# Four causal taps computed out of PSUM, two row normalisations on ScalarE, and new slots for the users of one PSUM bank

## The diff under test

The buffer pad is gone. ScalarE now writes the last tap with the bias from PSUM (fb) straight into zz, in place of a copy of fb into pad, and VectorE adds the other three taps with fb, shifted by 1 to 3 tokens, as their source; two of them stand in one piece of the schedule and one in the next. TensorE waits for these taps before it writes fb again, and the second half of a front chunk comes 4 pieces after the first, not 2. Both row normalisations of the attention part move from one tensor_scalar on VectorE to an activation on ScalarE, for which VectorE first works out minus mean times rstd (128x1). The slots of the front, of dt, of B and of keys and values, and the pieces of the attention, are renumbered.

```diff
...
     CT = 32
     FF = w1_d.shape[0]
     FC = FF // P
-    PAD = TAPS - 1
     BG = 4
-    N_CONSTS_V = 8
+    N_CONSTS_V = 7
     NP = NS // 2
     LN_EPS = 1e-5
     Q_EPS = 1e-8
...
         xT = sb("xT", [P, 2, KM, TOK])
         ctxT = sb("ctxT", [P, KM, TOK])
         xres = sb("xres", [P, B, DM])
-        pad = sb("pad", [P, B, PAD + L])
         zz = sb("zz", [P, 2, TOK])
         sg = sb("sg", [P, 2, TOK])
         xg = sb("xg", [P, 2, C, 2, TOK])
...
         mv = [sb(f"mv{i}", [P, 2]) for i in range(2)]
         lv = [sb(f"lv{i}", [P, 1]) for i in range(2)]
         rs = [sb(f"rs{i}", [P, 1]) for i in range(2)]
+        nm = [sb(f"nm{i}", [P, 1]) for i in range(2)]
         x1 = sb("x1", [P, DM])
         x1b = sb("x1b", [P, 2, DM])
         x1T = sb("x1T", [P, KM, L])
...
         kv_full = sem("kv_full")
         bp_full = sem("bp_full")
         dtp_full = sem("dtp_full")
-        x_copied = sem("x_copied")
+        tap_done = sem("tap_done")
         res_copied = sem("res_copied")
         kv_copied = sem("kv_copied")
         b_copied = sem("b_copied")
...
         ln_mv = [sem("ln1_mv"), sem("ln2_mv")]
         ln_lv = [sem("ln1_lv"), sem("ln2_lv")]
         ln_rs = [sem("ln1_rs"), sem("ln2_rs")]
+        ln_nm = [sem("ln1_nm"), sem("ln2_nm")]
         x1_done = sem("x1_done")
         x1b_done = sem("x1b_done")
         x1T_full = sem("x1T_full")
...
 
             return SUMS * (C * t.t + c) + sum(1 if k in PAIRED else min(n - 2 * k, 2)
                                               for k in range((n + 1) // 2))
-        FRONT_AT = (7, 16, 25, 34)
+        FRONT_AT = (7, 17, 28, 39)
+        RES = 4
         FRONT_PIECES = 11
-        KV_AT = {0: 0, 14: 1, 47: 2, 50: 3}
-        DT_AT = (53, 2, 20, 38)
+        KV_AT = {0: 0, 15: 1, 46: 2, 52: 3}
+        DT_AT = (54, 2, 23, 34)
         DT_PIECES = 6
-        B_AT = 45
+        B_AT = 50
         ATT_AT = (3, 19, 35, 51)
-        ATT_PIECES = 38
+        ATT_PIECES = 40
 
 
 
 
         WOUT, RES1 = (3, 5, 7, 13), (4, 6, 8, 14)
-        STATS1, RS1, X1, X1_BIAS, X1T, X1T_COPY, Q, Q_COPY = 6, 7, 8, 9, 9, 10, 11, 12
-        SCORES, MAXIMA, EXPS = (13, 16, 19, 22), (14, 17, 20, 23), (15, 18, 21, 24)
-        PT_FULL, PT_COPY, VALUES, OT_COPY = (16, 19, 22, 25), (17, 20, 23, 26), (18, 21, 24, 27), (19, 22, 25, 28)
-        OQ, ON, ONT, ONT_COPY, WO, RES2, RS2, X2 = 29, 30, 31, 32, 33, 34, 35, 37
+        STATS1, RS1, NM1, X1, X1_BIAS, X1T, X1T_COPY, Q, Q_COPY = 6, 7, 8, 9, 10, 10, 11, 12, 13
+        SCORES, MAXIMA, EXPS = (14, 17, 20, 23), (15, 18, 21, 24), (16, 19, 22, 25)
+        PT_FULL, PT_COPY, VALUES, OT_COPY = (17, 20, 23, 26), (18, 21, 24, 27), (19, 22, 25, 28), (20, 23, 26, 29)
+        OQ, ON, ONT, ONT_COPY, WO, RES2, RS2, NM2, X2, X2_MAX = 30, 31, 32, 33, 34, 35, 36, 37, 38, 39
 
         def front_buffers(f, chunk):
 
...
                 z, sigmoid = front_buffers(f, chunk)
                 if piece == 1:
                     act.wait_ge(xp_full, j + 1)
-                    act.wait_ge(conv_step, TAPS * j)
-                    nc.scalar.copy(pad[:, :, PAD:], fb[:, :].rearrange("p (b l) -> p b l", b=B)).then_inc(x_copied, 1)
-                if piece == 3:
-                    act.wait_ge(rp_full, j + 1)
                     used = buffers_used(f, chunk)
                     if used is not None:
                         act.wait_ge(xg_done, used)
+                    nc.scalar.activation(z[:, 0, :], fb[:, :], ACT.Identity, bias=cb[:, chunk:chunk + 1],
+                                         scale=cw[:, chunk, TAPS - 1:TAPS]).then_inc(tap_done, 1)
+                if piece == RES + 1:
+                    act.wait_ge(rp_full, j + 1)
                     nc.scalar.copy(z[:, 1, :], fb[:, :]).then_inc(res_copied, 1)
                 if piece == 6:
                     act.wait_ge(res_copied, j + 1)
-                    act.wait_ge(conv_step, TAPS * j + TAPS)
+                    act.wait_ge(conv_step, (TAPS - 1) * (j + 1))
                     nc.scalar.activation(sigmoid, z, ACT.Exp, scale=-1.0).then_inc(sg_exp, 1)
                 if piece == 8:
                     act.wait_ge(sg_cut, j + 1)
...
                 act.wait_ge(ln_lv[which], i + 1)
                 nc.scalar.activation(rs[which][:, :], lv[which][:, :], ACT.Exp, scale=-0.5).then_inc(ln_rs[which], 1)
 
+            def normed(which, i, dst, row, done):
+                act.wait_ge(ln_nm[which], i + 1)
+                nc.scalar.activation(dst, row, ACT.Identity, bias=nm[which][:, :], scale=rs[which][:, :])\
+                    .then_inc(done, 1)
+
             def exps(i, g):
                 act.wait_ge(max_done, NG * i + g + 1)
 
...
                 i = B * a.t + b
                 if n == RS1:
                     norm(0, i)
+                if n == X1:
+                    if b or not is_first(a):
+                        act.wait_ge(x1b_done, i)
+                        act.wait_ge(x1T_full, i)
+                    normed(0, i, x1[:, :], r1[:, b, :], x1_done)
+                if n == X2:
+                    if b >= 2:
+                        act.wait_ge(x2_stored[b % 2], 16 * (2 * a.t + b // 2))
+                    elif not is_first(a):
+                        act.wait_ge(x2_stored[b % 2], 16 * (2 * a.t))
+                    if b >= 2 or not is_first(a):
+                        act.wait_ge(mx_done, i - 1)
+                    normed(1, i, x2[:, b % 2, :], r2[:, b % 2, :], x2_done)
                 if n == X1T_COPY:
                     act.wait_ge(x1T_full, i + 1)
                     nc.scalar.copy(x1T[:, :, :], ab[:, 0:KM * L].rearrange("p (k l) -> p k l", k=KM))\
...
                 dve.wait_ge(f_link, links[0])
 
             nc.vector.memset(eps[:, :], LN_EPS).then_inc(consts_v, 1)
-            nc.vector.memset(pad[:, :, 0:PAD], 0.0).then_inc(consts_v, 1)
             nc.vector.memset(mxs[:, B:B + 1], 0.0).then_inc(consts_v, 1)
             nc.vector.memset(ob[:, 0:L], 0.0).then_inc(consts_v, 1)
             nc.vector.memset(Va[:, :, :, :, :], 1.0).then_inc(consts_v, 1)
...
             def front(f, chunk, piece):
                 j = C * f.t + chunk
                 z, sigmoid = front_buffers(f, chunk)
-                if 2 <= piece < 2 + TAPS:
-                    tap = TAPS + 1 - piece
-                    if piece == 2:
-                        dve.wait_ge(x_copied, j + 1)
-                        used = buffers_used(f, chunk)
-                        if used is not None:
-                            dve.wait_ge(xg_done, used)
-                    else:
-                        dve.wait_ge(conv_step, TAPS * j + piece - 2)
-                    acc = z[:, 0, :].rearrange("p (b l) -> p b l", b=B)
-                    src = pad[:, :, tap:tap + L]
-                    if piece == 2:
-                        ins = nc.vector.tensor_scalar(acc, src, cw[:, chunk, tap:tap + 1], cb[:, chunk:chunk + 1],
-                                                      ALU.mult, ALU.add)
-                    else:
-                        ins = nc.vector.scalar_tensor_tensor(acc, src, cw[:, chunk, tap:tap + 1], acc,
-                                                             ALU.mult, ALU.add)
-                    ins.then_inc(conv_step, 1)
+                if piece in (2, 3):
+                    for back in ((1, 2) if piece == 2 else (3,)):
+                        if back == 1:
+                            dve.wait_ge(tap_done, j + 1)
+                        else:
+                            dve.wait_ge(conv_step, (TAPS - 1) * j + back - 1)
+                        acc = z[:, 0, :].rearrange("p (b l) -> p b l", b=B)[:, :, back:]
+                        src = fb[:, :].rearrange("p (b l) -> p b l", b=B)[:, :, 0:L - back]
+                        nc.vector.scalar_tensor_tensor(acc, src, cw[:, chunk, TAPS - 1 - back:TAPS - back], acc,
+                                                       ALU.mult, ALU.add).then_inc(conv_step, 1)
                 if piece == 7:
                     dve.wait_ge(sg_exp, j + 1)
                     nc.vector.tensor_scalar(sigmoid, sigmoid, BIG, 0.0, ALU.min, ALU.max).then_inc(sg_cut, 1)
...
                 dve.wait_ge(ln_stats[which], value)
                 nc.vector.bn_aggr(mv[which][:, :], st[which][:, :]).then_inc(ln_mv[which], 1)
 
-            def normed(which, i, dst, row, done):
+            def minus_mean(which, i):
                 dve.wait_ge(ln_rs[which], i + 1)
-                nc.vector.tensor_scalar(dst, row, mv[which][:, 0:1], rs[which][:, :], ALU.subtract, ALU.mult)\
-                    .then_inc(done, 1)
+                nc.vector.scalar_tensor_tensor(nm[which][:, :], mv[which][:, 0:1], -1.0, rs[which][:, :],
+                                               ALU.mult, ALU.mult).then_inc(ln_nm[which], 1)
 
             def attention(a, b, n):
                 i = B * a.t + b
...
                     if b == 0:
                         dve.wait_ge(r1_done, B * a.t + 1)
                     norm(0, r1[:, b, :])
```

(25 more changed lines are left out.)

## What the kernel has to compute

```python
def _layernorm(x):                          # over the 256 features
    return (x - mean(x)) / sqrt(var(x) + 1e-5)
# state-space block
x_ssm, res = split(x @ W_in.T)              # 512 + 512 channels
x_ssm = silu(conv(x_ssm, W_conv, 4 taps, causal, per channel) + b_conv)
B = x_ssm @ W_x.T[:, 16:32];  dt = softplus(x_ssm @ W_dt.T + b_dt)
h = exp(dt * A) * h + dt * B * x_ssm        # 16 states per channel, along the tokens
y = (h.sum(-1) + D * x_ssm) * silu(res)
x = _layernorm(x + y @ W_out.T)
# cross attention, 16 heads of 16
x = _layernorm(x + softmax(mask(q @ k.T / 4)) @ v @ w_o + b_o)
# feed-forward, activations and weights rounded to 8 bit levels, scales from global maxima
x = _layernorm(x + quant_linear(relu(quant_linear(x, w1, b1)), w2, b2))
```

## Where the time went without the edit

| | |
|---|---|
| time, median of 3 (lowest to highest) | 1517.26 us (1514.56 to 1524.19) |
| profiled execution: its own time, its span | 1523.62 us, 1521.8 us |
| TensorE matmul busy | 1247.1 us (82%) |
| VectorE busy | 1205.9 us (79%), 1614 instructions |
| ScalarE busy | 898.0 us (59%), 1966 instructions |
| GpSimd busy | 1042.8 us (69%), 788 instructions |
| scans on VectorE, L1035 | 512, 608.5 us, 1208 ns each |
| drives on GpSimd, L636 | 512, 674.2 us, 1329 ns each |

### Its profile

How to read it: one execution, slowest core, us unless ns; L and a number is a source line. 1 busy time by engine, 2 the same in 40 slices (tenths; PEclk the granted TensorE clock), 3 DMA queues, 4 the chain that set the end, 5 groups by cost and what they waited for, 6 DMA issues and landing times. The chain is left out here.

```text
span 1521.8 us, 18744 instructions
## 1 busy us (share of the span) xinstructions
PE 1247.1 (82%) x4962; PEld 608.2 (40%) x4962; DVE 1205.9 (79%) x1614; ACT 898.0 (59%) x1966; POOL 1042.8 (69%) x788
## 2 busy tenths in 40 slices
PE   5676888989898988989888988898899888658785
PEld 1232253445334543444334533453345435433243
DVE  4488679878987899769978887888888885537898
ACT  4355447666666566546666566656665674646565
POOL 3599979877887788767977787778877780000154
PEclk9788899999989998999999999999999999987999
DMA  5300400021001300130013001200031003000011
GB/s 161 125 1 0 145 2 4 9 91 77 7 8 50 116 6 6 50 118 8 8 50 118 8 8 50 104 8 7 16 138 63 8 9 113 28 11 14 1 42 70
DMA packets 49589, 70.64 MB, mean 46 GB/s; under 512 B 12624, under 2 KB 40144, under 8 KB 45392
## 3 DMA queue, kind: packets, MB, share of 16 engines
q1 hardware_dynamic: 49488, 69.46, 13.3%
HBM read 56.58 MB, written 8.65 MB: 43 GB/s over the span
## 5 line engine op out<-in xcount | busy, mean ns | idle before, releaser
L636 POOL TENSOR_TENSOR u<-v,Bb 128x512 f32<-128x512 f32 x512 | 674.2, 1329 | 212.4 <-DVE he L1035 186.8
L1035 DVE TENSOR_TENSOR_SCAN he<-bank,u 128x512 f32<-128x512 f32 x512 | 608.5, 1208 | 46.9 <-ACT bank L783 30.9
L783 ACT ACTIVATE bank<-dt,A 128x508 f32<-128x508 f32 x512 | 351.6, 690 | 160.4 <-DVE he L1035 155.6
L1337 PE MATMUL bank<-he,identf 128*128 128x512 f32 x512 | 270.5, 655 | 3.3 <-DVE he L1035 3.3
L1332 PE MATMUL bank<-he,identf 128*128 128x512 f32 x256 | 152.6, 680 | 118.5 <-POOL he L640 105.1
L799 ACT ACTIVATE Pr<-bank,nmax 128x128 f32<-128x128 f32 x512 | 145.3, 367 | 99.4 <-DVE nmax L1081 99.4
L640 POOL TENSOR_TENSOR he<-he 128x512 f32<-128x512 f32 x128 | 180.9, 1414 | 0.5 <-DVE he L1035 0.5
L1337 PEld LDWEIGHTS bank<-he,identf 128*128 128x128 f32 x512 | 104.7, 209 | 133.6 <-issue 113.3
L1081 DVE TENSOR_REDUCE nmax<-bank 128x4 f32<-128x512 f32 x128 | 86.5, 676 | 61.8 <-PE bank L1361 61.8
L1360 PE MATMUL bank<-KB,x1T 128*128 128x512 f32 x256 | 134.3, 607 | 0.1
L1323 PE MATMUL bank<-xg,w_dt 128*128 128x512 f32 x256 | 119.7, 611 | 9.2 <-DVE Va L1022 7.9
(11 more groups left out here) (153 smaller groups left out, 1802.4 us busy)
## 6 DMA issues: line engine op xcount, KB each, us to landing
Bb<-b_rows SPq DMA_DIRECT2D x32, 1024.0 KB, 7.2
KB<-kT SPq DMA_DIRECT2D x512, 8.0 KB, 1.8
xT<-in_xT SPq DMA_DIRECT2D x8, 512.0 KB, 9.9
ctxT<-in_ctxT SPq DMA_DIRECT2D x8, 512.0 KB, 3.9
xres<-in_x SPq DMA_DIRECT2D x8, 512.0 KB, 6.1
x_rows<-x SPq DMA_DIRECT2D x32, 128.0 KB, 1.9
Bb<-x_rows SPq DMA_DIRECT2D x8, 512.0 KB, 7.6
xg<-in_w SPq DMA_DIRECT2D x2, 1024.0 KB, 6.8
```

What stands on the lines that cost most here:

```text
L636: nc.gpsimd.tensor_tensor(u[:, n % 4, :], v[:, c % 2, :], Bb[:, n, :], ALU.mult).then_inc(u_done, 1)
L783: nc.scalar.activation(dA[n % 2][:, :].rearrange("p (b l) -> p b l", b=B)[:, :, 1:], dt[:, c % 2, :].rearrange("p (b l) -> p b l", b=B)[:, ...
L1035: nc.vector.tensor_tensor_scan(he[:, n % 8, :], dA[n % 2][:, :], u[:, n % 4, :], 0.0, ALU.mult, ALU.add)\
L1337: mm(ysum[:, :], identf[:, :], he[:, n % 8, :], start=n == 0, stop=n == NS - 1).then_inc(sum_done, 1)
```

## Expected

The prediction took VectorE to bound the loop, with TensorE as busy: about 80 us less VectorE work, times 0.58, gives 46 us, and 1517 - 46 = 1471 us, with a range from 1445 to 1505 us.

## On the chip

The edit cost 4.4% of the run time.

| | before | after |
|---|---|---|
| time, median | 1520.72 us (4 runs, 1514.56 to 1526.6) | 1588.66 us (4 runs, 1580.67 to 1591.13) |
| ratio, 95% interval | | 1.0438 (1.0377 to 1.0499), slower |
| profiled execution, its span | 1523.62 us, 1521.8 us | 1591.13 us, 1589.3 us |
| first scan starts at | 58.9 us | 72.1 us |
| from the first scan to the last one's start | 1199.7 us | 1252.0 us |

The account below looks back on a forecast made before the run.

Parts of the forecast that it names:

- VectorE is the engine that the others follow: In the loop over the tiles, VectorE was taken to set the pace, busy for 470.2 of 560 us.
- VectorE loses about 80 us: Taps and normalisations leaving VectorE, less minus-mean instructions: net 40.7 us of 560, about 80 us over the kernel.
- ScalarE has the room: ScalarE, busy 350.4 of 560 us, can take 28 normalisations of at most 387 to 500 ns, about 13 us per stretch.
- A little over half of the 80 us reaches the end: With TensorE as busy, its order fixed and hand-overs both ways, 80 x 0.58 = 46 us comes off the kernel's time.
- The strongest way to end slower: Late third tap delays a chunk's second projection, state sums and scans, 1 us in 28 chunks: 1535 us; slower, chance 0.06.

## Afterwards

### Why the prediction was wrong

The forecast was 1471 us, faster; it became 1588.66 us, 4.4% slower. **The main cause of the outcome is the new order of work in TensorE's program, not any instruction that was moved.** The attention's pieces from the q projection on stand one piece later, and this puts the q projection and the last product with the values behind the state sum of a chunk's last slot (slot 15 of 16). The values' projection had to follow from slot 14 to 15, as the last product of the former sequence reads the buffer that it fills. That state sum waits for GpSimd's addition of two states, and TensorE's idle time ahead of it grew from 40.6 to 104.5 us over the kernel. In the tile looked at it was 3.72 us, with ready work behind the wait for the last 1.9; the work then ran in a burst at a lower clock while VectorE idled. VectorE's idle time ahead of the values' addition was 95.8 us over the kernel, where it had been 14.4; some of it is an older wait moved, as the 53.0 us that VectorE had idled in the loop ahead of the softmax reciprocals went to 0.2. The proof is by putting the order back. With the attention's numbers alone as they were, the loop from first to last scan fell from 1252.0 to 1215.0 us (kernel 1552.85) and TensorE's idle time ahead of those state sums to 48.8; with the values' projection at slot 14 as well, and a second bank for the first tile's front, the loop fell to 1198.8 us, beside 1199.7 before the change. The other way round, the kernel before with the attention's pieces and the bank's users one slot later, and no instruction moved between engines, took 1618.53 us instead of 1521.04; with the bank's users alone later it took 1607.1 us, but there other waits grew too. Which of the attention's pieces weighs how much was not tried. The stretch of 13.2 us ahead of the loop has a cause of its own: in the first tile's front TensorE waits for the three taps before it may write the shared bank again, 3.2 us a chunk where a copy had cost it 0.7 to 0.9, and its next matmuls are slow; with a second bank there, the first scan came at 54.3 us instead of 72.1. The start of the kernel before is known to about 3 us only: in four profiled executions with that same front the first scan came at 55.9 to 58.9 us.

The Trainium skill, "PSUM — Partial Sum Buffer", section "Engine vs sequencer instructions", says that matmuls start and complete in program order; the trace agrees, as the q projection began 2.56 us after the state sum that had waited 3.72 us for GpSimd, though nothing of it depended on that sum.

Point by point:

- **VectorE is the engine that the others follow.** Not so far as that. In the whole change with attention, values' projection and start put right, VectorE was busy in the loop for 948.2 us instead of 1000.7, and the loop still took 1198.8 us instead of 1199.7; the work saved became idle time. With the normalisations alone moved, VectorE had 14.9 us less to do and the kernel took 1513.07 us beside 1521.04.
- **VectorE loses about 80 us.** It lost 51.9 us. The taps out of PSUM were well priced, 0.72 to 0.74 us each against 0.741. Two terms were mis-sized. The 64 minus-mean instructions were put at 0.2 us and took 0.56, or 35.9 us instead of 12.8: in the kernel with the normalisations alone moved, two in three ran until a GpSimd instruction ended, and the rest took 0.14 us. And other instructions took longer in turn, the 30 clamps of the SiLU (128x1024) 1.25 us on average instead of 1.05, 6.2 us in all, a term that the sum did not have. These two make up 29 us, about what is missing.
- **ScalarE has the room.** Right, though its share was priced low: a normalisation took 0.59 to 0.61 us there, not at most 0.39 to 0.50, and the activation that took the copy's place 0.78 us instead of 0.59. It got 34.5 us more, and the normalisations on it cost nothing that can be measured (1552.85 us with them there, 1548.19 with them on VectorE, in the same order otherwise).
- **A little over half of the 80 us reaches the end.** This is the step that failed: none of it did, and the span grew by 67.5 us. It took TensorE's order for fixed and counted only durations, while the renumbering was in the diff: it named the two new pieces of the attention and priced them at 1 us in the last tile, and never asked what each moved piece now stands behind. The last tile, which holds no front at all, took 142.7 us from its first scan to its last instead of 131.1, and 137.3 with the attention's numbers put back. The factor itself, a little over half, was a guess that fits one part: the normalisations alone saved 14.9 us of VectorE and 8 us of time.
- **The strongest way to end slower: TensorE waits for the third tap before the second projection.** That mechanism is real where nothing covers it, in most of the 13.2 us ahead of the loop. In the loop it isn't what made the loss: with the taps still out of the shared bank, the loop's 52.3 us came back when the order of the attention and of one values' projection did. The case gave 1535 us as its time, and 1588.66 was measured, by another mechanism.

What stays open: why the taps' saving on VectorE brings nothing in the loop. The kernel with the whole change in the former order of attention and values has 1198.8 us from first to last scan, and the one with only the normalisations moved has 1190.8 us with 42.8 us more of VectorE work. By tile, against the kernel before, the former is 2.4 us longer in the first two tiles together, 7.5 us shorter in the next five and 4.3 us longer in the last; these are single executions. The longer hold of the bank by the taps and the remaining new slots (front chunks at 17, 28 and 39, B at 50) were not tried apart.

The lock that the minus-mean instructions seem to meet is told by the Trainium skill, "SBUF — State Buffer", section "SBUF: two separate sides": a VectorE instruction with two SBUF inputs and a GpSimd instruction that reads SBUF exclude one another for the whole instruction. The trace agrees: in the kernel with the normalisations alone moved, all 41 such instructions of over 0.3 us ended within 0.02 us after the end of a GpSimd instruction.

### What to carry to other kernels

Where engines run in program order, a renumbered schedule is a change of its own: list for each moved piece which waits now stand ahead of it, above all a wait for another engine's late result, before any duration is added up. Keep work that will be ready ahead of such a wait; here one slot for the attention's pieces and one for a values' projection were worth 53 us of 1589. And when an instruction is taken from a nearly full engine, look first at whether its idle time or another engine's ends the slots, as saved work may only turn into idle time.

### What the runs showed of the hardware

- Idle stretches of TensorE could cost twice here. After 3.72 us of idle time the q projection took 2.08 us instead of 1.16, with the clock granted at 0.64 over the four us from 740. With the bank's users alone one slot later, TensorE was busy for 2.34 of the six us before 821 us and stood idle for 2.35 us just before the eight matmuls of the B projection (128x512, 16 columns of weights), which took 6.41 us in all, at 0.58; in the kernel before they took 3.6. Over the kernel the granted clock went from 0.938 to 0.922.
- Moving a few users of one bank by one slot cost the kernel before 5.8% (1607.1 us) with every instruction the same.
- An instruction of one element per partition on VectorE took from 0.13 to 2.19 us, in the kernel with the normalisations alone moved; the long ones ended with a GpSimd instruction.
